# Causal mask of one-head maximum pieces: added by VectorE while it takes the maximum, instead of written into the bank by ScalarE

**Profiler page.** One profiled execution on the slowest core, in us unless ns is written; L12 is line 12 of the kernel. 1 busy time (PEld: TensorE's weight loads), 2 busy tenths in 40 slices (PEclk: granted clock), 3 DMA queues, 4 the chain that ended last, 5 costly groups with the idle time before them and its releaser, 6 DMA issues.

```text
span 1602.3 us, 22120 instructions; the slowest of 8 cores (1591.9 to 1602.3 us)
## 1 busy us (share of the span) xinstructions
PE 1415.1 (88%) x7206; PEld 884.7 (55%) x7206; DVE 1136.8 (71%) x1707; ACT 982.3 (61%) x1788; POOL 802.2 (50%) x634
## 2 busy tenths in 40 slices
PE   3699999878899999899899999889999999975975
PEld 2455455445566665565555665565555665643545
DVE  4587776558869767587869766578869866756745
ACT  4258677878665765458565755548555765544853
POOL 5314000053776985145666975244566975223861
PEclk9679999889999999899999999899999999987997
DMA  3745303042423202573413202464323201634202
GB/s 92 123 97 117 72 1 64 18 109 57 108 62 80 46 1 60 136 176 87 91 41 81 54 1 57 129 169 105 73 54 86 54 1 45 151 108 93 54 1 60
DMA packets 97601, 120.72 MB, mean 75 GB/s; under 512 B 22776, under 2 KB 65184, under 8 KB 97488
## 3 DMA queue, kind: packets, MB, share of 16 engines
q1 hardware_dynamic: 97232, 119.24, 32.3%
q10 hardware_dynamic: 256, 0.07, 0.0%
HBM read 47.70 MB, written 2.33 MB: 31 GB/s over the span
## 4 chain that ended last, share of the span: by engine, by line
PE 56%; DVE 11%; DMA 8%; ACT 7%; SPq 6%; POOL 6%; issue 5%; ACTq 0%; DVEq 0%; POOLq 0%
PE psA L2150 9%; PE psA L2099 6%; PE psA L2130 6%; PE psA L2131 5%; PE psA L1901 4%; PE psA L2211 4%; PE psA L1919 3%; POOL xw L1498 3%; PE psA L1930 3%; PE psA L2047 3%; PE psA L2048 3%; PE psA L2049 3%; DMA rbp<-rab 3%; DVE mxp L2471 2%; DMA qs<-qs 2%
## 5 line engine op out<-in xcount | busy, mean ns | idle before, releaser
L1498 POOL TENSOR_TENSOR xw<-xw,prob 128x512 f32<-128x512 f32 x284 | 368.8, 1299 | 59.9 <-ACT prob L1708 24.4
L1708 ACT ACTIVATE prob<-psA 128x512 f32<-128x512 f32 x480 | 269.7, 595 | 184.4 <-PE psA L2131 151.7
L2150 PE MATMUL psA<-prob,vv 128*64 128x256 f32 x1920 | 252.0, 389 | 3.1 <-DVE inner L2589 2.8
L2429 DVE RECIPROCAL rden<-psA 128x256 f32<-128x256 f32 x104 | 182.4, 1754 | 82.7 <-PE psA L2165 80.5
L2471 DVE TENSOR_REDUCE mxp<-psA 128x1 f32<-128x512 f32 (+2 forms) x356 | 215.4, 665 | 26.5 <-PE psA L2099 25.7
L2099 PE MATMUL psA<-ks,qs 128*128 128x512 f32 (+3 forms) x624 | 197.7, 399 | 34.6 <-ACT psA L1721 25.8
L2130 PE MATMUL psA<-qs,ks 128*128 128x512 f32 x480 | 215.8, 450 | 11.3 <-ACT psA L1734 4.8
L1721 ACT ACTIVATE psA<-maskq 128x512 f32<-128x512 bf16 (+1 forms) x288 | 156.9, 562 | 76.9 <-DVE mxp L2471 46.8
L2131 PE MATMUL psA<-qs,ks 128*128 128x512 f32 x480 | 191.6, 399 | 0.0
L2376 DVE TENSOR_REDUCE mxp<-psA 128x1 f32<-128x1024 f32 x128 | 152.1, 1220 | 46.7 <-PE psA L1901 46.6
L1498 POOL TENSOR_TENSOR xw<-prob 128x512 f32<-128x512 f32 x92 | 119.3, 1298 | 130.8 <-ACT prob L1708 100.5
(11 more groups left out here) (215 smaller groups left out, 2411.4 us busy)
## 6 DMA issues: line engine op xcount, KB each, us to landing
qs<-qt SPq DMA_DIRECT2D x96, 256.0 KB, 4.3
rbp<-rab SPq DMA_DIRECT2D x112, 192.0 KB, 3.6
spread<-routing_weights SPq DMA_DIRECT2D x48, 256.0 KB, 3.8
est<-in_L_ffn_wg SPq DMA_DIRECT2D x56, 128.0 KB, 2.3
est<-in_L_ffn_wu SPq DMA_DIRECT2D x56, 128.0 KB, 2.7
ed<-in_L_ffn_wd SPq DMA_DIRECT2D x56, 128.0 KB, 2.9
qs<-qs SPq DMA_DIRECT2D x24, 256.0 KB, 4.9
qst<-thi SPq DMA_DIRECT2D x32, 128.0 KB, 3.3
```

What stands on the lines that cost most here:

```text
L1498: g.tensor_tensor(total, before, prob[:, x % PLACES, :], ALU.add).then_inc(s_su, 1)
L1708: act(prob[:, x % PLACES, :], psS[:, x % 2, :], ACT.Exp, scale=float(HD) ** -0.5).then_inc(s_ex, 1)
L2150: ins = mm(psO[T % 2][c * HD:(c + 1) * HD, 0:2 * P], vv[:, kt, g * HD:(g + 1) * HD], prob[:, x % PLACES, c * 2 * P:(c + 1) * 2 * P], start ...
L2429: vec.reciprocal(rden[:, T % 2, :], psO[T % 2][:, 2 * P:4 * P]).then_inc(s_rd, 1)
```

**Timings so far.**

- time, median of 3 runs: 1608.02 us (1604.81 to 1718.77)
- time of the profiled execution: 1604.16 us
- its span (slowest core, 3): 1602.3 us
- spans of the eight cores: 1591.9 to 1602.3 us
- mean granted clock of TensorE: 0.932 to 0.940
- busy: TensorE, VectorE, ScalarE, GpSimd: 1415.1, 1136.8, 982.3, 802.2 us
- chain that ended last: TensorE 56%, VectorE 11%, DMA 8%, ScalarE 7%

**Task.**

```python
# x: (2, 1024, 128). First an attention with 16 heads of 8 (not touched here), then four layers:
L, NH, NKV, HD, FF, E = 4, 16, 4, 64, 256, 8
for l in range(L):
    h = rms(x) ; q, k, v = h @ wq, h @ wk, h @ wv          # q and k rotated (rope)
    scores = einsum('bhqd,bhkd->bhqk', q, k) / sqrt(HD)
    scores = scores + causal_bias                          # 0, or -1e9 above the diagonal
    attn = softmax(scores)                                 # needs the maximum of each row
    x = clip(x + (attn @ v) @ wo, -100, 100)
    x = clip(x + moe(rms(x)), -100, 100)                   # 8 experts, top 2
```

**Change tried.** Masked one-head pieces no longer have the mask in the bank: ScalarE's write for them is gone, and so is the identity matmul of the two that had that. VectorE reads the bank and the mask, adds them, writes the sum back over the bank and gives the maximum, in one instruction. Pieces of two and four heads keep the mask written by ScalarE. The mask's values are the same. The scheduler's plan follows (no write for these pieces, the cost of the reading left as it was), and its table of leads and slacks is a new one, so that the orders of all engines in the four layers are others.

```diff
+LOWEST = -3.0e38
...
+def masked_by_reader(k, n, t, m):
+
+    return has_mask(k, n, t, m) and pieces(k, n, t)[m][1] == 1
+
+
+def masked_in_bank(k, n, t, m):
+    return has_mask(k, n, t, m) and not masked_by_reader(k, n, t, m)
+
+
-SEEDED = [{item: i for i, item in enumerate(it for it in EARLY[k] + MAIN[k] if it[0] == "M" and has_mask(k, *it[1:]) and BEFORE[k][it] and BEFORE[k][it][0] != "J")}
+SEEDED = [{item: i for i, item in enumerate(it for it in EARLY[k] + MAIN[k] if it[0] == "M" and masked_in_bank(k, *it[1:]) and BEFORE[k][it] and BEFORE[k][it][0] != "J")}
           for k in range(2)]
...
-NETWORK_SLACK = {"tensor": 130, "scalar": 370, "vector": 220, "gpsimd": 1830, "sync": 20}
+NETWORK_SLACK = {"tensor": 110, "scalar": 410, "vector": 170, "gpsimd": 750, "sync": 5900}
...
-NETWORK_TURNING = 2630
+NETWORK_TURNING = 3560
...
-            stage("tensor", ("M", l, n, t, m), streamed(wide, k1 - k0) + (has_mask(k, n, t, m) and not seeded) * streamed(1, wide * P),
+            stage("tensor", ("M", l, n, t, m), streamed(wide, k1 - k0) + (masked_in_bank(k, n, t, m) and not seeded) * streamed(1, wide * P),
...
-                masked = has_mask(k, n, t, m) and seed is None
+                masked = masked_in_bank(k, n, t, m) and seed is None
...
-                vec.tensor_reduce(dst, bank, AX.X, ALU.max).then_inc(s_mr, 1)
+                if masked_by_reader(k, n, t, m):
+                    vec.tensor_tensor_reduce(out=bank[:, 0, :], in0=bank[:, 0, :], in1=maskq[k][:, CH - (k1 - k0):CH], scale=1.0, scalar=LOWEST,
+                                             op0=ALU.add, op1=ALU.max, accum_out=dst[:, 0:1]).then_inc(s_mr, 1)
+                else:
+                    vec.tensor_reduce(dst, bank, AX.X, ALU.max).then_inc(s_mr, 1)
```

More of the change, by code:

```diff
@@ L407 @@
-NETWORK_TURNING = 2630
+NETWORK_SLACK = {"tensor": 110, "scalar": 410, "vector": 170, "gpsimd": 750, "sync": 5900}
+NETWORK_LEAD = {("tensor", "D"): 2300, ("tensor", "G"): 131100, ("tensor", "J"): 87400, ("tensor", "M"): -200, ("tensor", "O"): 2600,
+                ("tensor", "P"): -5400, ("tensor", "Row", "A"): 2300, ("tensor", "Row", "S"): 7700, ("tensor", "Row", "V"): 2400,
+                ("tensor", "S"): 500, ("tensor", "T"): 15900, ("tensor", "Ug"): 10900, ("tensor", "Uu"): -14100, ("tensor", "V"): 1500,
+                ("tensor", "W"): -11100, ("tensor", "Y"): -13600, ("tensor", "Yt"): -9300, ("scalar", "Eh"): -61600, ("scalar", "H"): 32400,
+                ("scalar", "J"): 35800, ("scalar", "Mz"): 5400, ("scalar", "Nh"): 79600, ("scalar", "Nm"): 20000, ("scalar", "Row", "Nd"): 32000,
+                ("scalar", "S"): 6500, ("scalar", "Si"): -8000, ("scalar", "W"): -2000, ("vector", "D"): -6200, ("vector", "Hf"): -61200,
+                ("vector", "Hw"): -334000, ("vector", "K"): -24400, ("vector", "M"): -11200, ("vector", "O"): 10000, ("vector", "P"): -23700,
+                ("vector", "Row", "Na"): -6200, ("vector", "X"): 17300, ("gpsimd", "A"): 1400, ("gpsimd", "L"): 1600, ("gpsimd", "S"): -39700,
+                ("sync", "J"): -7300, ("sync", "Q"): -8200}
```

**Forecast.** TensorE was taken to bound the attention stages (busy 1415 of 1602 us). Some 15 us from the mask wait and 5 from the crowded stretch, the rest even, made 18 to 20 us less than 1608: 1589 us, range 1570 to 1607.

**Outcome.** New time over old: 0.9953, so close to no change.

| | before | changed kernel |
|---|---|---|
| median of 5 runs | 1606.05 us (lowest 1603.23) | 1597.00 us (1594.99 to 1598.60) |
| ratio, 95% interval | 1 | 0.9953 [0.9938, 0.9968] |
| ratio in a second measurement (the last of the experiments) | 1 | 0.9941 [0.9908, 0.9975] |
| TensorE busy, mean of the eight cores | 1414.6 us | 1403.5 us |
| TensorE not busy, mean of the eight cores | 181.1 us | 186.0 us |

The change makes the kernel 0.5% faster, 7.5 us by the ratio. The last two lines are worked out from each core's span and its busy time, in one execution of each kernel.

What follows compares the result with a forecast made beforehand.

Steps and rivals of the forecast that it cites:

- 15 of the 25.8 us that TensorE waits for the mask come back: Attention stages: of TensorE's 25.8 us waiting for ScalarE's mask, some 15 return, the rest turning into waits for VectorE.
- a term of its own: ScalarE's relief, some 120 us of work, counts only where it is nearly full, 280 to 420 us: about 5 us.
- The reading costs 690 to 750 ns, at most 15 us in all, mostly hidden: VectorE's two-operand reading of the bank: 690 to 750 ns, at most 15 us more over 222 pieces, mostly hidden.
- The rival with a fused instruction at half the rate: VectorE's reading takes 1.3 us a piece, adding 135 us; a third surfaces, about 1640 us; slower by over 2%: 0.07.
- The crowded stretch: From 280 to 420 us, ScalarE busy 112.6 of 140 us and TensorE idle for 24: relief gives about 5 us.
- The readings and the remade orders are even, within 2 us: VectorE's longer readings and the engines' remade orders were taken as even, minus 2 to plus 2 us.
- The two terms for the write and for ScalarE's load: Some 15 us back from TensorE's mask wait, and about 5 us from ScalarE's relief at 280 to 420 us.
- The terms that were put at nothing: VectorE's longer readings and the remade orders, taken together as even, minus 2 to plus 2 us.

**Why the prediction was wrong.**

**The main cause of the outcome.** The gain is what was left of three effects, and each of them can be read from kernels that differ in it alone. The mean span of a core, in us, on dies where no core's mean granted clock was under 0.928 (standard errors 0.3 to 0.9; the kernels with 1638.7 and 1588.2 us ran on a second chip, where the kernel before took 1593.9):

| | mask written by ScalarE | mask added by VectorE's reading | no mask on these pieces, plain maximum |
|---|---|---|---|
| orders of before | 1593.8 (before) | 1592.0 | 1586.8 |
| new orders | 1638.7 | 1588.2 (changed kernel) | 1582.3 |

Taking ScalarE's write off (and two small mask matmuls of TensorE with it) gives 7.0 us, the fused reading, which adds the mask and takes the maximum in one instruction of the source, costs 5.2 us (5.9 in the new orders), and the new orders give 3.8 us (4.5 with the plain maximum). By the slowest core of each die the same effects are 7.4, 6.5 (4.4) and 4.7 (2.6) us, so each is good to some 2 us. The new orders gain only without the one-head writes: with these put back, each where ScalarE can first do it, the kernel took 1.0279 of before's time [1.0227, 1.0330]. Whether a table of leads made anew for the kernel with the writes would have gained as much was not tried. The mask change alone took 0.9998 of before's time [0.9986, 1.0010], and the whole 0.9953 [0.9938, 0.9968].

**"15 of the 25.8 us that TensorE waits for the mask come back." This step failed.** The wait did go: 2.4 us of it are left. But with the write gone and the plain maximum as reader, where nothing else was made dearer, the kernel was only 7.0 us faster, and this holds what ScalarE's lighter load gave, for which the prediction had a term of its own. With the mask change alone TensorE's waits for ScalarE fell from 74.2 to 51.4 us and those for VectorE rose from 61.5 to 81.0: the bank that ScalarE no longer fills has still to be freed by VectorE, and the plain maximum as reader does not change that (in the mean of the eight cores 81.2 us with it and 80.9 with the fused reading). A row in the list of waits is what ended last, and not what a removal gives back. The prediction took two fifths off for that, and more was due.

**"The reading costs 690 to 750 ns, at most 15 us in all, mostly hidden." The size was right, the hiding was not.** The add and maximum measured 714 ns against 682, and a read of the accumulator of 140 ns follows it, which the prediction did not think of; as the two overlap, VectorE's busy time rose by 11 us over 224 pieces, and each maximum was ready 84 to 91 ns later. It was not hidden: 5.2 us of time in the orders of before and 5.9 in the new ones. How the price reaches the time was not traced; TensorE's waits for VectorE are hardly shorter with the plain maximum. The rival with a fused instruction at half the rate put a third of its price on the path; its size was far off (the piece measured 773 ns and not 1.3 us), but its question was the right one.

**"The crowded stretch gives about 5 us." Not where it was put.** From 280 to 420 us ScalarE's work fell from 112.6 to 103.0 us, and TensorE was busy for 116.8 us after 116.3. Over the whole kernel ScalarE's load does count for something: with 206 copies of the mask, 104 us of work, given back to ScalarE in the old orders but off the banks, the kernel took 1603.72 us for 1601.78, and 3.6 us more by the measure of the table. The size of the term was near, and that is luck, as its place was not.

**"The readings and the remade orders are even, within 2 us." Each was larger, and they nearly cancelled.** The reading took 5.2 us, and the new orders gave 3.8. The gain of the orders did not come from idle time. In the mean of the eight cores TensorE's busy time was 1410.0 us with the mask change alone, and 1403.5 and 1405.7 in the two profiles of the changed kernel, with the same matmuls; not busy it was for 181.9, 186.0 and 183.1 us. These are single executions, and 1414.6 us before, in the same orders as the 1410.0, shows how far such a number moves. A part of the fall can be seen. TensorE's list has 388 changes between its narrow matmuls (values and denominators) and its wide ones in the old orders and 362 in the new. What one costs, in a stretch of the timeline of the kernel before (start, us, engine, line):

```profile
887.83 1.03 PE L2150 MATMUL psA<-prob,vv 128*64 128x256 f32 x8
888.79 0.50 PE L2130 MATMUL psA<-qs,ks 128*128 128x512 f32 x1
889.13 0.40 PE L2131 MATMUL psA<-qs,ks 128*128 128x512 f32 x1
889.37 0.39 PE L2099 MATMUL psA<-ks,qs 128*128 128x512 f32 x1
```

The first wide matmul after the narrow ones has its follower 0.34 us behind it, the next one 0.24 us: about 0.1 us for the change. The Trainium skill, on the page "TensorEngine Tiling (Array Packing)", section "Key Properties", has it that changing the tiling mode drains the engine; the trace agrees, with this 0.1 us. A pause costs about as much here: the first wide matmul of 512 columns after one has its follower 0.31 to 0.34 us behind it. An estimate from these rows is 26 changes at 0.1 us, 2.6 us. The number of changes does not settle the busy time, though: with the same 362 changes and the mask written by ScalarE it was 1420.7 us. The rest was not traced to its source.

**The whole.** The forecast was 18 to 20 us faster, and it was 7.5 by the ratio. (The terms as written, 15 and 5 with 2 us either way, make 18 to 22.) The two terms for the write and for ScalarE's load, 20 us together, measured 7.0. The terms that were put at nothing measured 5.2 us against and 3.8 us for, so that they came to 1.4 us against, within the 2 us that were allowed for the pair: that they nearly cancelled is luck.

**What to carry to other kernels.**

When an engine is taken out of a handover between two others, do not take its wait row for the gain: here 25.8 us of waiting for ScalarE went, and the write's removal gave 7.0 us together with all that ScalarE's lighter load was worth. When work moves to another engine, look in the timeline at how its instructions follow each other before adding their times: 714 and 140 ns against 682 look like 172 ns more, and were some 50 ns of the engine's time and 84 to 91 ns of delay. And try a structural change and the orders made for it apart, each with the old state of the other: the new orders gave 3.8 us with the write gone, and cost 44.9 us with the writes put back by a plain rule.

**What the runs showed of the hardware that was not expected.**

- The fused add and maximum with an accumulator output runs as two instructions, 714 and 140 ns for 128x512 in PSUM, though it reads two operands and writes the bank back. The second starts about 0.08 us before the end of the first, and the next piece starts together with it, so that 224 pieces took 11 us more of VectorE's busy time than the plain maximum of 682 and 552 ns.
- Putting 206 copies of 505 to 652 ns back onto ScalarE, at 55% busy, cost 1.9 us by the medians and 3.6 us on quiet dies, while 11 us more on VectorE, at 71 to 72% busy, cost 5.2 us.
